# Node rows turned by VectorE in 32x32 blocks during the edge groups, instead of by TensorE in the node stage

## What was changed

VectorE turns x in units of 192 rows from the third edge group on (eight per group). SyncE loads pairs of units so that 32-row blocks of each 128-feature chunk lie on 32 lanes; one DVE transpose turns all 32x32 blocks of a unit; the turned unit is stored to a table in HBM, from which the node stage loads x with features on partitions. Four of the five places for turned units are mish's e, n and f buffers, idle between the halves of a group. The rows of W3 are loaded in the matching order. To make room, edge_attr is held for one group at a time. turn_x goes, its two PSUM banks go to W4's results (four banks in turn), and y stays in PSUM.

```diff
-            sp.dma_start(ea_all[0:LE, GT:ET], ea_rows[:, GT:ET]).then_inc(loaded_ea_rest, 16)
+            def load_ea(g):
+                if g > 0:
+                    sp.wait_ge(ea_cat_ready, g)
+                sp.dma_start(ea_row[0:LE], ea_rows[:, g * GT:(g + 1) * GT]).then_inc(loaded_ea, 16)
+            load_ea(0)
...
+            load_ea(1)
...
             for i in range(PIECES):
...
+            load_ea(2)
+            for i in range(2):
+                sp.wait_ge(table_set[i], 16 * len(range(i, PIECES, 2)))
+            for i in range(2):
+                load_pair(i)
+            for g in range(1, NG - 1):
+                load_dst(g)
+                if g + 2 < NG:
+                    load_ea(g + 2)
+                for i in range(PER // 2 * (g - 2), PER // 2 * (g - 1)):
+                    if i < 0:
+                        continue
+                    for u in (2 * i, 2 * i + 1):
+                        if u < UNITS:
+                            store_unit(u)
+                    if 2 * (i + 2) < UNITS:
+                        load_pair(i + 2)
...
             def ea_split(g):
-                rows = ea_all[0:LE, bass.ds(g * GT, GT), :]
+                rows = ea_row[0:LE]
+                dve.wait_ge(loaded_ea, 16 * (g + 1))
...
+            def turn_unit(g, i):
+                if i >= units_of(g):
+                    return
+                u, slot = PER * (g - 2) + i, UNIT_SLOT[i]
...
+                dve.wait_ge(block_in[i // 2 % 2], 16 * KC * (PER // 4 * (g - 2) + i // 4 + 1))
+                if past(unit_stores(slot, g, i)):
+                    dve.wait_ge(unit_stored[slot], 16 * unit_stores(slot, g, i))
+                dve.transpose(x_turned[slot][:, :, 0:blocks * SQ].rearrange("p c (i b) -> p c i b", b=SQ),
+                              x_block[:, i // 2 % 2, first:first + blocks, :].rearrange("p i (c a) -> p c i a", a=SQ)
+                              ).then_inc(unit_turned, 1)
...
             def group(g):                     # DVE
                 ea_split(g + 1)
                 mish_blocks(g, 0, before_last=before_last)
                 ft_lo(g + 1, 1)
+                turn_two(g, 0)
                 z_lo(g - 1, 1)
                 ft_lo(g + 1, 2)
                 ft_lo(g + 1, 3)
+                turn_two(g, 2)
...
-                mish_blocks(g, KC)
+                mish_blocks(g, KC, before_n=lambda b: units_out(g, b))
...
-                pe.wait_ge(y_ready, a + k - 1)               # w4_product
+                pe.wait_ge(w_ready, a + k - 3)
...
             def step(a, b, n, live):          # PE
                 if live(a, n + 4, BLOCKS):
                     w3_block(a, b, n + 4)
-                if live(a, n + 9, NT):
-                    turn_x(a, b, n + 9)
```

More of the change, by code:

```diff
@@ L57, in gnn_kernel @@
     WARM = 18
+    SQ = 32
+    UB = 6
+    UN = UB * SQ
+    UNITS = -(-N // UN)
+    UNIT_SLOT = (0, 1, 2, 3, 0, 1, 4, 3)
+    PER = len(UNIT_SLOT)
+    assert PER * (NG - 3) >= UNITS > PER * (NG - 4) and P % SQ == 0 and PER == 8
     PT = NT + GT
@@ L61, in gnn_kernel @@
     pre = nc.dram_tensor("pre_table", (PT * P, H), F32).ap()
+    x_table = nc.dram_tensor("x_table", (P, KC, UNITS * UN), F32).ap()
     dst_rows = nc.dram_tensor("dst_rows", (ET, LE), F32).ap()
@@ L86, in gnn_kernel @@
     b2_col = place("b2_col", [P, KC], F32)
[L87 to L90, removed]
     src_all = place("src_all", [P, ET], I32)
@@ L115, in gnn_kernel @@
     align()
[L116 to L119, removed]
+    at_buf = at[0]
+    mish_buf = place("mish_buf", [P, 2, 3, H], F32)
+    e_buf, n_buf, f_buf = (mish_buf[:, :, i, :] for i in range(3))
     at_w2 = at[0]
@@ L138, in gnn_kernel @@
     align()
-    at_ea = at[0]
+    at_ea_cat = at[0]
     ea_cat = place("ea_cat", [P, GT, P], F32R)
@@ L144, in gnn_kernel @@
     agg = place("agg", [P, GT, H], F32)
-    at_ea_all = at[0]
-    ea_all = place("ea_all", [P, ET, D], F32)
+    at_rows = at[0]
+    b3_row = place("b3_row", [P, H], F32)
+    b4_row = place("b4_row", [P, H], F32)
+    gamma_row = place("gamma_row", [P, H], F32)
+    beta_row = place("beta_row", [P, H], F32)
+    x_row = place("x_row", [P, RING, H], F32)
+    x_block = place("x_block", [P, 2, 2 * UB, P], F32, at_rows)
+    x_turned = [place(f"x_turned{i}", [P, KC, UN], F32, at_buf + i * KC * UN * 4) for i in range(4)]
+    x_turned.append(place("x_turned4", [P, KC, UN], F32, at_rows + 4 * UB * P * 4))
+    assert (4 * UB * P + KC * UN) * 4 <= (4 + RING) * H * 4 and 4 * KC * UN <= 6 * H
+    at_ea = at[0]
+    same_last3 = place("same_last3", [P, GT * LE], F32R)
+    ea_row = place("ea_row", [P, GT, D], F32, at_ea)
+    assert GT * D <= GT * LE
     n_across = place("n_across", [P, GT], F32)
@@ L149, in gnn_kernel @@
     same_last = [place(f"same_last{j}", [P, (j + 1) * LE], F32R) for j in range(GT - 1)]
-    same_last.append(place("same_last3", [P, GT * LE], F32R, at_ea_all + RING * H * 4))
+    same_last.append(same_last3)
     dst_row = place("dst_row", [P, GT * LE], F32, at_same_last)
@@ L160, in gnn_kernel @@
     w1e_in = place("w1e_in", [P, H], F32, at_z)
-    assert at_h + (XC + 2 * KC) * H * 4 <= at_ea and 2 * KC * H * 4 <= (XC + KC) * H * 4
+    assert at_h + (XC + 2 * KC) * H * 4 <= at_ea_cat and 2 * KC * H * 4 <= (XC + KC) * H * 4
     w3a = [place(f"w3a_{s}", [P, KC, H], F32R, at_w1 + i * KC * H * 4) for i, s in enumerate(("hi", "lo"))]
@@ L169, in gnn_kernel @@
     ut = [place(f"ut_{s}", [P, 2, KC, RING * P], F32R, at_h + i * 2 * KC * RING * P * 4) for i, s in enumerate(("hi", "lo"))]
-    assert at_h + 4 * KC * RING * P * 4 <= at_ea
-    x_row = place("x_row", [P, RING, H], F32, at_ea_all)
-    assert at_ea_all + RING * H * 4 <= at_end
+    assert at_h + 4 * KC * RING * P * 4 <= at_ea_cat
     pre_row = place("pre_row", [P, 2, RING, H], F32, at_w2)
@@ L178, in gnn_kernel @@
     z_last = [place(f"z_last_{s}", [P, GT, H], F32R, at_w2 + i * GT * H * 4) for i, s in enumerate(("hi", "lo"))]
-    unused = place("unused", [P, 4, H], BF16, at_f)
+    unused = place("unused", [P, 4, H], BF16, at_buf + H * 4)
     ps = nc.alloc_psum_tensor("ps", [P, 8, H], F32).ap()
@@ L190, in gnn_kernel @@
     loaded_pad = nc.alloc_semaphore("loaded_pad")
-    loaded_ea_first = nc.alloc_semaphore("loaded_ea_first")
-    loaded_ea_rest = nc.alloc_semaphore("loaded_ea_rest")
+    loaded_ea = nc.alloc_semaphore("loaded_ea")
     loaded_w1a = nc.alloc_semaphore("loaded_w1a")
@@ L259, in gnn_kernel @@
     add_row_ready = nc.alloc_semaphore("add_row_ready")
-    turned_node = nc.alloc_semaphore("turned_node")
+    block_in = [nc.alloc_semaphore(f"block_in{i}") for i in range(2)]
+    unit_turned = nc.alloc_semaphore("unit_turned")
+    unit_stored = [nc.alloc_semaphore(f"unit_stored{i}") for i in range(5)]
     xt_hi_ready = nc.alloc_semaphore("xt_hi_ready")
@@ L316, in o_bank, with unit_stores, units_of @@
     def o_bank(a, k):
[L318 to L322, removed]
+        if isinstance(a, int) and a + k >= NT - 3:
+            return (BLOCK + 2, BLOCK + 3, BLOCK)[a + k - NT + 3]
+        return (TURN, TURN + 1, ROWS, ROWS + 1)[k % 4]
     def nodes(a, k):
         return REST if isinstance(a, int) and a + k == NT - 1 else P
+    def unit_stores(slot, g, n):
+        return UNIT_SLOT.count(slot) * (g - 2) + UNIT_SLOT[0:n].count(slot)
+    def units_of(g):
+        return min(PER, UNITS - PER * (g - 2)) if isinstance(g, int) else PER
     def width(a, k):
@@ L400, in _, with load_pair @@
                              ).then_inc(table_set[i % 2], 16)
+            def load_pair(i):
+                if i >= 2:
+                    sp.wait_ge(unit_turned, 2 * i - 2)
+                row = 2 * i * UN
+                full, rest = divmod(min(2 * UN, N - row), SQ)
+                for jj in range(KC):
+                    lanes, cols = slice(jj * SQ, (jj + 1) * SQ), slice(jj * P, (jj + 1) * P)
+                    if full:
+                        sp.dma_start(x_block[lanes, i % 2, 0:full, :],
+                                     x[row:row + full * SQ, cols].rearrange("(i b) e -> b i e", b=SQ)).then_inc(block_in[i % 2], 16)
+                    else:
+                        sp.dma_start(x_block[jj * SQ:jj * SQ + rest, i % 2, 0, :], x[row:N, cols]).then_inc(block_in[i % 2], 16)
@@ new lines, in store_unit @@
+            def store_unit(u):
+                slot = UNIT_SLOT[u % PER]
+                sp.wait_ge(unit_turned, u + 1)
+                sp.dma_start(x_table[:, :, u * UN:(u + 1) * UN], x_turned[slot]).then_inc(unit_stored[slot], 16)
+            load_ea(2)
[15 more added lines that the diff above has]
+                        load_pair(i + 2)
@@ L401, in _ @@
             for tile_, v in ((b4_row, b4), (gamma_row, gamma), (beta_row, beta)):
                 sp.dma_start(tile_, row(v)).then_inc(loaded_rows, 16)
-            for g in range(1, NG - 1):
-                load_dst(g)
             sp.wait_ge(turned_x, XC * NG)
```

(109 more changed lines are left out.)

5 lines of the change are left out of this document (removed).

## The program it belongs to

```python
def mish(x): return x * tanh(softplus(x))
ef = concat([x[src], x[dst], edge_attr], -1)      # 5000 edges, 512 + 512 + 64
h = mish(ef @ W1 + b1)
m = mish(h @ W2 + b2)
agg = segment_sum(m, dst)                         # dst is sorted
u = mish(concat([x, agg], -1) @ W3 + b3)          # 10000 nodes, 512 + 512
y = x + (u @ W4 + b4)
y = layernorm(y) * gamma + beta
out = layernorm(x + y)
```

## Where the time went without the edit

| | us |
|---|---|
| measured, median of 3 | 1062.06 (1060.15 to 1062.59) |
| profiled execution: its own time | 1062.57 |
| profiled execution: span | 1060.8 |
| TensorE (PE) busy | 1038.8 (98%) |
| VectorE (DVE) busy | 819.6 (77%) |
| ScalarE (ACT) busy | 705.0 (66%) |
| GpSimd (POOL) busy | 545.2 (51%) |
| PE, DVE busy in 60 to 108 us (second edge group) | 47.94, 35.29 of 48 |
| PE, DVE busy in 252 to 300 us (edge groups) | 47.96, 33.06 of 48 |
| PE, DVE busy in 700 to 800 us (node stage) | 99.70, 87.98 of 100 |
| PE turn_x, 316 transposes (line 977) | 46.9, 273 ns each |

### One profiled run, no edit

The page is one execution under the profiler, slowest core; times in us unless marked ns, Lnnn a source line. Parts: engine busy times, 40 slices in busy tenths (PEclk is TensorE's granted clock), DMA queues, the critical chain, the costliest instruction groups (busy, mean ns, idle before and its releaser), DMA issues. The chain is left out here.

```text
span 1060.8 us, 17082 instructions
## 1 busy us (share of the span) xinstructions
PE 1038.8 (98%) x5069; PEld 862.5 (81%) x5069; DVE 819.6 (77%) x1474; ACT 705.0 (66%) x1230; POOL 545.2 (51%) x722
## 2 busy tenths in 40 slices
PE   8899999999999999999999999999999999999996
PEld 7788888888888888888787788888888888888884
DVE  4786677675868585858746988889888888888887
ACT  3555464555555555554747878787878787888876
POOL 5221233232323233210153868686877787877787
PEclk9999999999999999999999999999999999999999
DMA  7799844232333233332456446454545455545422
GB/s 217 218 345 374 279 75 89 50 78 55 73 59 69 59 69 59 69 95 64 104 90 204 154 155 187 154 174 149 169 158 168 154 184 163 161 159 164 137 72 80
DMA packets 76580, 146.84 MB, mean 138 GB/s; under 512 B 9055, under 2 KB 12353, under 8 KB 76417
## 3 DMA queue, kind: packets, MB, share of 16 engines
q1 hardware_dynamic: 64382, 114.92, 33.6%
q0 software_dynamic: 12160, 31.46, 14.5%
HBM read 93.61 MB, written 52.74 MB: 138 GB/s over the span
## 5 line engine op out<-in xcount | busy, mean ns | idle before, releaser
L529 POOL DMA_INDIRECT pre_table<-agg,add_now x36 | 60.8, 1688 | 222.7 <-PE ps L760 105.8
L306 PE MATMUL ps<-w_hi,ut_hi 128*128 128x512 f32 x316 | 130.7, 414 | 0.0
L306 PE MATMUL ps<-ft_hi,w_hi 128*128 128x500 f32 x320 | 124.5, 389 | 1.1 <-DVE ft_lo L1471 1.1
L306 PE MATMUL ps<-xt_hi,w3a_hi 128*128 128x512 f32 (+1 forms) x320 | 123.8, 387 | 1.4 <-DVE xt_lo L1660 1.4
L308 PE MATMUL ps<-w_hi,ut_lo 128*128 128x512 f32 x316 | 124.2, 393 | 0.0
L307 PE MATMUL ps<-ft_lo,w_hi 128*128 128x500 f32 x320 | 124.0, 388 | 0.0
L308 PE MATMUL ps<-ft_hi,w_lo 128*128 128x500 f32 x320 | 124.0, 388 | 0.0
L308 PE MATMUL ps<-xt_hi,w3a_lo 128*128 128x512 f32 (+1 forms) x320 | 123.6, 386 | 0.0
L307 PE MATMUL ps<-w_lo,ut_hi 128*128 128x512 f32 x316 | 122.9, 389 | 0.0
L307 PE MATMUL ps<-xt_lo,w3a_hi 128*128 128x512 f32 (+1 forms) x320 | 122.9, 384 | 0.0
L599 POOL TENSOR_TENSOR x_again<-x_again,beta_row 128x512 f32<-128x512 f32 (+1 forms) x79 | 118.7, 1510 | 0.2
(11 more groups left out here) (150 smaller groups left out, 2786.4 us busy)
## 6 DMA issues: line engine op xcount, KB each, us to landing
pre_table<-b_row SPq DMA_DIRECT2D x20, 1024.0 KB, 5.5
x_row<-in_x SPq DMA_DIRECT2D x78, 256.0 KB, 4.0
x_again<-in_x SPq DMA_DIRECT2D x78, 256.0 KB, 2.8
pre_row<-pre_table SPq DMA_DIRECT2D x78, 256.0 KB, 4.2
out_rows<-o_row SPq DMA_DIRECT2D x78, 256.0 KB, 3.0
w_in<-in_L_gnn_W SPq DMA_DIRECT2D x5, 1024.0 KB, 7.8
dst_row<-dst_rows SPq DMA_DIRECT2D x9, 244.1 KB
ea_all<-in_edge_attr SPq DMA_DIRECT2D x1, 1125.0 KB
```

Source lines behind the costliest of these rows:

```text
L306: pe.matmul(out_, lhs[0], rhs[0], start=first, stop=False)
L529: pool.indirect_dma_start(out=pre, out_offset=bass.IndirectOffsetOnAxis(ap=add_now[:, j:j + 1], axis=0), in_=agg[:, j, :], in_offset=None, ...
```

## Timing with the edit

Change in run time: +9.0%.

The changed kernel takes 1156.03 us (median of 4 runs, 1154.49 to 1158.56) against 1061.11 us for the kernel before, measured beside it: a ratio of 1.0896, 95% interval 1.0869 to 1.0922. It is 95 us slower; 1075 us was forecast, with 1093 as the upper end of the range.

A forecast was written before the change was run, and what follows sets the result against it. TensorE, busy 98% of the span, was taken to bound the kernel: 1062 - 33 (transposes removed) + 2 (unit loads and stores) + 44 (wait for late edge rows) = 1075 us, range 1060 to 1093.

The forecast's parts named there:

- the loads and stores of the units may cost a little more; I count 2 us in all: Edge groups: SyncE's transfers of x units, with VectorE's added transposes fitting its idle time, were to add 2 us in all.
- The rival, VectorE's own work: Edge groups: eight added transposes at 1.0 us, 8 us per group against some 14 us idle; no chance given.
- The late edge rows: Second group's start: rows land at about 122, VectorE stands 45 us, TensorE about 41 plus some 3; 44 us counted.
- The node stage: Four transposes off TensorE in each of 79 node tiles: 35 us saved at most, 33 us counted.
- 3 us for one gap: After TensorE's wait in the second group: some 3 us more at a lower clock.
- The direction: Whole kernel: slower, chance 0.84, against 0.12 for faster and 0.04 for same.

## Afterwards

### Why the prediction was wrong

**The step that failed: "the loads and stores of the units may cost a little more; I count 2 us in all".** They cost 90 us, and they are the main cause of the 95 us. With VectorE's transposes kept and the transfers of units left out the kernel took 1066.3 us instead of 1156.0, and the seven groups that turn x (the third to the ninth of ten) fell from 452.9 to 361.9 us (359.0 before the change). The prediction priced the transposes on VectorE against VectorE's idle time, an average over the group, and looked at no such account for the DMA engines: on average they have room (share 0.34 in these groups before, 0.60 after), but the loads and stores can only run in the stretch in which mish's buffers are free and a place for the next pair comes free. There GpSimd's gathers of rows of x and its adds to the table also run. All of it kept the DMA engines busy for 35 us on end, in a stretch that had been planned as the second half of a 51 us group, and left them idle in the other half. VectorE, in order, waited 67.3 us in all for loads and 46.9 us for stores that free mish's buffers, and z_lo, from which TensorE's next sum comes, and mish stood behind it: TensorE was idle for 64.6 us of the seven groups instead of 0.3.

The Trainium skill, "DMA: Bandwidth & Descriptors", section "Issuing engines are not separate DMA queues", says that DMAs from different issuing engines end on the same 16 engines and interleave. This case's traces agree: GpSimd's gathers of rows of x took 7.5 us (median) from issue to landing beside the loads and stores that SyncE issues, and 3.7 us where those were left out.

**What made the transfers dear.** Three things, from three runs. With the loads left out and the stores kept the kernel took 1066.5 us: the stores alone fit. A store then took 6.0 us from issue to landing, with the loads beside it 10.8 us. With the same bytes in pieces of 3 to 6 KB instead of 512 and 768 bytes the kernel took 1107.8 us; the crowded stretch went only from 35 us at 263 GB/s to 32 us at 291 GB/s, but a store landed after 6.7 us. With the same transfers in another order, the next group's loads behind the stores that free mish's buffers, it took 1119.9 us, with a crowded stretch of 33 us. So the length of the burst is not the whole of it; how soon the transfer that VectorE waits for comes within it counts as well. The two savings, 48 and 36 us, are parts of the same 90 and need not add up; they were not tried together.

The same page, section "Specifications", gives 512 B as the least transfer for the line rate. Here pieces of 512 and 768 B, beside the gathers, moved less than long ones on fully busy engines (263 against 291 GB/s), so at that size the measurement does not show the full rate.

**The rival, VectorE's own work.** A transpose of 128x768 took 0.95 us (1.0 was estimated). Eight of them in each of six groups and five in the seventh added 2.9 us in all when nothing had to be loaded or stored. That part of the 2 us was right.

**The late edge rows.** The prediction saw that the load of the third group's edge rows stands behind the last piece of the table, and priced it at 44 us. The wait was there: VectorE stood 39.3 us for the rows and TensorE 34.2 us for z_lo behind it. By the trace the stretch grew by 33.2 us, and with the one load issued earlier the kernel took 1127.6 us, 28.4 less. The mechanism was right, its size a third to a half too big: the rows landed at 114.9 us, not 122, because the table drained 10 us sooner (its last piece was issued before 108.8 us instead of at 118.7), and mish caught up. With this loss and without the transfers of units the kernel took 1066.3 us, 6 us more than the kernel before, measured beside it (ratio 1.0060).

**The node stage.** 33 us were expected from the four transposes per node tile taken off TensorE; the stretch from the tenth group's start to the end shrank by 31.6 us, from 571.3 to 539.7. With both losses out the kernel took 1036.8 us, 24 us less than before (ratio 0.9779, 0.9757 to 0.9801). The rest of the gain, some 7 us, goes with a wait of VectorE for the destinations' row (9.1 us, 2.4 before), whose load now stands behind the table and the loads of the first two pairs.

**The sum.** 1061 - 32 (node stage) + 33 (late edge rows) + 94 (seven groups) = 1156 us. The direction was forecast, for the smaller of two reasons: the one that was named makes the kernel slower by 6 us, both together by 95. That the direction came out as forecast is thus in large part luck.

**The clock added to it.** After TensorE had stood 5.48 us for z_lo in one group, the granted clock read 0.50, the lower of the two levels (1.2 GHz), and the starts of its matmuls lay 0.42 us apart instead of 0.23 until about 338.4 us; so such a gap cost more than the wait. The prediction allowed 3 us for one gap; TensorE waited 22 times for z_lo or mish, 96 us in all, of which 34.2 us was the one wait behind the late edge rows. TensorE's busy time separates the two shares in the seven groups: of the 94 us, 64 are idle time of TensorE, and some 30 are longer busy time (388.3 us instead of 358.7) at a mean granted clock of 0.94 instead of 1.00. With the transfers of units left out TensorE was busy for 361.6 us there, at 1.00.

**Left open.** Whether the loads alone, without the stores, would fit, and so whether the loads or the sum of all transfers is too much; whether order and long pieces together, or loads spread over the idle half of the group with more places for them, would make the change faster than the kernel before. None of these was tried.

### What to carry to other kernels

When work moves from an engine to "idle" time elsewhere, make the same account for the DMA engines as for the compute engines, and make it for the stretch in which the transfers are allowed to run, not for the average: count the bytes between the moment a buffer comes free and the moment it is wanted, and divide by a rate that the trace shows for pieces of that size. Then ask which of them the computing engine needs first. Borrowed buffers shorten that stretch, and an engine that runs in order hands every late transfer on to work that has nothing to do with it. A load that used to come in one early piece, and is cut up to save room, takes over the place in the queue at which it is now issued.

### What the runs showed that was not expected

w_row, which read y from SBUF before and reads it from PSUM now, while GpSimd adds rows in SBUF, took 1232 ns (mean) before and 743 ns after; its shortest before was 761 ns, its longest 1851 ns, and after the change the range is 737 to 752 ns. So on average some 490 ns of its time before were not its own. GpSimd's addition of beta_row in place gained too: 1510 ns (mean) before, 1307 after. Both kernels' row for that line (min/median/max):

```profile
L1721 DVE SCALAR_TENSOR_TENSOR w_row<-y_row,rstd,x_again x73: 761/998/1851, 583.8 to 1038.4; 128x512 f32<-128x512 f32 x73
```

```profile
L1791 DVE SCALAR_TENSOR_TENSOR w_row<-ps,rstd,x_again x79: 737/742/752, 709.3 to 1149.6; 128x512 f32<-128x512 f32 x78, 16x512 f32<-16x512 f32 x1
```

The Trainium skill, "SBUF — State Buffer", section "SBUF: two separate sides", says that a VectorE operation with two SBUF inputs and a GpSimd operation that reads SBUF lock each other out of a shared port pair. The rows agree for this operation: with one of its two inputs in PSUM the spread is gone. The reverse does not show: xt_lo, both of whose inputs lie in SBUF now, took 662 ns after 656 before.
